# Two projection stages: values' products moved between those of queries and keys, transfers of rows and attention in quarters, the first loads for the attention spread over the entries

## The chip, the cores and the metric

One core of a Trainium2 chip. The time is device microseconds of one execution, the median of three runs. The engines are named as in the profile: PE is the matrix engine and PEld its weight loads, DVE, ACT and POOL compute, SP only issues transfers. POOL issues some transfers too, on a queue of its own.

## The reference

Two layers of graph attention over eight entries of 1024 nodes with 384 features and 12 heads of 32:

```
h = relu(layernorm(x))
x = x + att0(h)     # q, k, v = h@Wq+bq, h@Wk+bk, h@Wv+bv; scores/sqrt(32) + beta*adj, masked where adj <= 0; softmax; @v
h = relu(layernorm(x))
x = x + att1(h)     # q, k, v = h@Wq.T, h@Wk.T, h@Wv.T+bv; scores*384**-0.5 + adj; softmax; @v; then @Wo.T + bo
```

All in float32. To keep that precision a product is made of parts: each operand is split into a high part, rounded to float32r (the type that PE is given), and a low part, the rest; three passes (high x high, high x low, low x high) over three blocks of 128 features are nine matmuls.

## The kernel before

It runs in stages, with a barrier between them: the first projections (`project`, layer 0), the first attention (`attend`), the second projections (layer 1), the second attention, a guard that runs only for rows of a certain kind, and `finish` with the output product. The change lies in `project` alone, but for one list of semaphores in `Shared`.

`project` goes over the eight entries. For each it makes 12 products of queries and keys ("units" u: queries or keys, three groups of 128 features, two halves of 512 columns) and 8 products of values (tiles t of 128 nodes). A product takes one of the entry's 20 slots; its result goes to one of four PSUM banks, by slot. Entry 0 makes values first, in slots 0 to 7, and then queries and keys; all other entries queries and keys in slots 0 to 11 and then values.

All engines follow the same slots, each with its instructions written out in order:

- PE (`multiply_qk`, `multiply_v`, both through `product`, L608) waits until the unit four slots before has left its bank (`unit_ready`).
- ACT (`qk_high`, L415 in layer 0, L417 in layer 1) copies a unit of queries or keys out as its high part, DVE (`qk_low`, L513) writes the low part. Two units make a pair, 1 MB, in `parts`, which has room for two pairs; ACT therefore waits on `qk_stored` until the pair before the last is stored.
- DVE (`v_ready`, L505) copies values out with their bias into one of two halves of `v_out`, each stored when it is full.
- SP stores a pair after its second unit (`store_qk`, L287) and values by halves (`store_v`, L292), in order, each after a wait for `unit_ready`.

In the same slots the next entry is prepared, by slot numbers that don't ask which product stands there (`looks`, `moments_at`, `norms`, `turns`, `lows`). From entry 1 on these are: slots 0 to 7, a tile's statistics on DVE (`look`, L463), in layer 1 after PE has turned a tile of the attention's result (`turn_att`, L592) and DVE has added it to x (L461); slot 8, the variance and its root; slots 9 to 16, `normalise` (L481); slots 11 to 18, PE turns a normalised tile (`turn_h`, L601) and ACT makes its high part (`relu_high`, L400); slots 12 to 19, DVE its low part (`relu_low`, L490). PE turns tile t only when the low part of tile t - 2 is made, since `turn_ps` has two halves. DVE does the low part of a turned tile after the values of its slot, and before the low part of that slot's queries or keys.

Transfers around it. POOL's queue carries x for the entry after next (`load_x`, 1.5 MB in one transfer, after the entry's rows have all been normalised: `x_free`), in layer 1 also the next entry's attention (`load_att`, two transfers, 1 MB and 0.5 MB, after all eight tiles have been turned) and the sum x1 (`store_x1`, 1.5 MB, after all eight additions). In layer 0 POOL also makes the attention's first bias tiles (`make_bias`: three operations on 128 x 1024, L178 to L182) from adjacency tiles that SP loads, one an entry in entries 1 to 5 and the last three at the end of entry 6.

SP also loads what the following attention needs first, the first group's queries and keys, in 16 transfers of 128 KB each (`load_queries`, four for each of four pieces of columns; `load_keys`, four for each of four heads). In layer 0 all 32 are issued in entry 6 between its last store of keys and the three adjacency tiles, and values of that entry are stored after them. In layer 1 the queries stand in entry 6, the keys after entry 7's last store of keys, since `parts` lies where the keys go.

At the start, layer 0, SP loads both halves of x, the identity and then the values' weights; DVE's order is variance, low part of the values' weights (`weights_low`), inverse, `normalise` of tiles 0 and 1. PE turns two tiles ahead of the first product.

Before the second attention POOL clears the semaphores of the first projections and the first attention, some fifty, then sets a tile to zero that DVE waits for.

The lines on which two pairs and one transfer at a time rest:

```python
act.wait_ge(qk_stored[k % 2], 16 * (e * (QK // 4) + k // 2 + 1))
...
pool.wait_ge(att_turned, NT * (e + 1))
load_att(e + 1)
store_x1(e)
```

Of the kernel before, what the change touches and what calls it, by code (L numbers as in the profile page):

```python
# [10 lines left out]
P = 128  # L11
# [68 lines left out]
class Shared:  # L80


    def __init__(self, nc, ctx):
# [18 lines left out]
        self.att_loaded = m.sem("att_loaded")  # L102
        self.last_w_loaded = m.sem("last_w_loaded")
# [81 lines left out]
def project(nc, layer, shared, x_in, adj_in, ident_in, beta_in, weights_in, biases_in, scratch, out_stored):  # L185
# [8 lines left out]
    ODD_TILES = NT - KD  # L194
    bq_in, bk_in, bv_in = biases_in
    with ExitStack() as ctx:
# [29 lines left out]
        x_loaded = [m.sem(f"x_loaded{i}") for i in range(2)]  # L226
        v_bias_loaded = m.sem("v_bias_loaded")
        x_free = m.sem("x_free")
        if layer == 0:
            qk_bias_loaded = m.sem("qk_bias_loaded")  # L230
            scaled = m.sem("scaled")
        else:
            att_loaded = m.sem("att_loaded")
# [19 lines left out]

        def slot_of_qk(e, u):
            return u + NT if e == 0 else u

        def slot_of_v(e, t):
            return t if e == 0 else t + QK
# [25 lines left out]
        def _(sp):  # L284
# [13 lines left out]
            if layer == 0:  # L298
                for half in range(2):
                    load_first_rows(sp, shared, first_x, x_in, half)  # L300
                sp.dma_start(ident[:], ident_in).then_inc(shared.ident_loaded, 16)
                load_weights(sp, shared, 0, weights_in, V_FIRST[0])
# [8 lines left out]
            for e in range(B):  # L311
                if e == 0:
                    for half in range(2):
                        store_v(e, half)
# [3 lines left out]
                for k in range(QK // 2):  # L318
                    store_qk(e, k)
                    if 1 <= e <= ODD_TILES and k == 1:  # L320
                        load_adj(e - 1)
                if e == B - 2:

                    for i in range(2):
                        sp.wait_ge(qk_stored[i], 16 * (QK // 4 + 1))
                    for c in range(CHUNKS):
                        load_queries(sp, shared, scratch, 0, c)
                if e == B - (2 if layer == 0 else 1):
                    for i in range(2):
                        sp.wait_ge(qk_stored[i], 16 * (QK // 4 * (e + 1) + 1))  # L330
                    for j in range(HG):
                        load_keys(sp, shared, scratch, 0, j)
                if e == B - 2:

                    sp.wait_ge(x_free, NT * B)
                    if layer == 1:
                        sp.wait_ge(x1_stored, 16 * B)
                    for q in range(ODD_TILES, NT):
                        load_adj(q)
                if e:  # L340
                    for half in range(2):
                        store_v(e, half)

        @block.gpsimd
        def _(pool):
            def load_att(e):
                slots = scratch.o[e * (KD * CHUNKS) + LATE:(e + 1) * (KD * CHUNKS) + LATE]
                pool.dma_start(att_pair, slots[0:2 * CHUNKS].rearrange("s p n -> p s n")).then_inc(att_loaded, 16)
                pool.dma_start(att_last, slots[2 * CHUNKS:].rearrange("s p n -> p s n")).then_inc(att_loaded, 16)

            def load_x(e):
                pool.dma_start(xs[e % 2], x_in[e].rearrange("(t p) d -> p t d", p=P)).then_inc(x_loaded[e % 2], 16)

            def store_x1(e):
                pool.wait_ge(x_added, NT * (e + 1))
                pool.dma_start(scratch.x1[e].rearrange("(t p) d -> p t d", p=P), xs[e % 2]).then_inc(x1_stored, 16)
# [4 lines left out]
            if layer == 0:  # L361
# [3 lines left out]
                load_x(1)  # L365
                pool.wait_ge(shared.beta_loaded, 16)
                for e in range(B):
                    if e + 2 < B:
                        pool.wait_ge(x_free, NT * (e + 1))
                        load_x(e + 2)  # L370
# [4 lines left out]
            else:  # L375
                load_x(1)
# [3 lines left out]
                for e in range(B):  # L380
                    if e + 1 < B:
                        pool.wait_ge(att_turned, NT * (e + 1))
                        load_att(e + 1)
                    store_x1(e)
                    if e + 2 < B:
                        pool.wait_ge(x1_stored, 16 * (e + 1))
                        pool.wait_ge(x_free, NT * (e + 1))
                        load_x(e + 2)
                pool.wait_ge(x1_stored, 16 * B)

        @block.scalar
        def _(act):
# [47 lines left out]
            for e in range(B):  # L440
                for slot in range(ENTRY_SLOTS):
                    u = slot - slot_of_qk(e, 0)
                    if 0 <= u < QK:
                        qk_high(e, u)
# [7 lines left out]
        def _(dve):  # L452
            def look(e, t):
# [3 lines left out]
                elif t == 0:  # L457
                    dve.wait_ge(x_loaded[e % 2], 16 * ((e + 1) // 2))
# [21 lines left out]
            def normalise(e, t):  # L480
                nc.vector.tensor_scalar(h[:, t], xs[e % 2][:, t], moments[:, t, 0:1], rstd[:, t:t + 1], ALU.subtract, ALU.mult).then_inc(h_ready, 1)  # L481
                if t == NT - 1:

                    dve.wait_ge(h_ready, (e + 1) * NT)
                    dve.nop().then_inc(x_free, NT)
# [44 lines left out]
            normalise(0, 3)  # L530
            look(0, 5)
            relu_low(0, 2)
# [28 lines left out]
            for e in range(B):  # L561
                for slot in range(NT if e == 0 else 0, ENTRY_SLOTS):
                    t, u = slot - slot_of_v(e, 0), slot - slot_of_qk(e, 0)
                    if e and 0 <= t < NT:
                        v_ready(e, t)
# [971 lines left out]
```

## Time and profile before

| | |
|---|---|
| median of 3 runs | 3754.16 us (3753.15 to 3755.98) |
| profiled execution | 3757.65 us, span 3755.8 us |
| mean granted clock of PE | 0.986 of full speed |
| first projections | 0 to 354 us: PE busy 329.0 us, 241 GB/s |
| second projections | 1780 to 2190 us: PE busy 366.9 us, 257 GB/s |

The two attentions fill most of the rest, with PE busy at 9 tenths and more in nearly every slice of the page; the output product takes the last 120 us. Busy time of PE says little by itself, since a wait for results hides between products; the timeline of PE shows where it stood idle, with the engine whose result ended the wait in brackets. Times in a timeline count from the start of the span.

### The profile page before, as it was taken

How to read it: one execution, taken by the hardware profiler on the slowest of the kernel's cores; microseconds unless marked ns; L12 is line 12 of the kernel's file. 1: busy time of each engine (PE TensorE's matmuls, PEld its weight loads, DVE VectorE, ACT ScalarE, POOL GpSimd, SP SyncE). 2: the span in 40 equal slices, each digit the busy share in tenths (PEclk: the TensorE clock that was granted, in tenths of full speed). 3: DMA queues.
4: the chain of work that ended last, by engine and by line, in shares of the span. 5: the costliest groups of instructions: out<-in, count | busy, mean ns of one | idle time of the engine just before them, and what ended most of it. 6: DMA issues, size and time to landing. Idle time of an engine off the chain costs nothing. (4 is left out here: it accounts for less than half of the span.)

```text
span 3755.8 us, 87023 instructions
## 1 busy us (share of the span) xinstructions
PE 3640.1 (97%) x31680; PEld 2887.9 (77%) x31680; DVE 3157.6 (84%) x5863; ACT 2929.7 (78%) x5373; POOL 734.7 (20%) x298
## 2 busy tenths in 40 slices
PE   8998999999999999999889999999999999999978
PEld 6887777777777777777777877777777777777768
DVE  6665999999999999998655579999999999999965
ACT  3233999999999999998222269999999999999951
POOL 1223445352617171600000000000000000000026
PEclk9999999999999999999899999999999999999989
DMA  6666435353434444442777744444343435343428
GB/s 241 238 232 225 142 97 149 89 151 102 144 104 132 131 120 136 115 125 70 251 263 264 262 156 133 122 125 140 114 133 105 140 101 152 92 149 93 140 93 288
DMA packets 336753, 569.16 MB, mean 152 GB/s; under 512 B 59025, under 2 KB 242290, under 8 KB 336338
## 3 DMA queue, kind: packets, MB, share of 16 engines
q1 hardware_dynamic: 325330, 518.01, 44.1%
q0 software_dynamic: 11008, 45.62, 3.7%
q8 instruction: 261, 4.28, 0.5%
q14 instruction: 154, 1.26, 0.1%
HBM read 386.47 MB, written 176.95 MB: 150 GB/s over the span
## 5 line engine op out<-in xcount | busy, mean ns | idle before, releaser
L888 DVE CUSTOM_DVE_ANT_0 rows_attend<-s_ps_attend,bias_shared 128x1024 f32<-128x1024 f32 x1536 | 1842.0, 1218 | 53.4 <-PE s_ps_attend L961 4.0
L852 ACT ACTIVATE rows_attend<-rows_attend,neg_max_attend 128x1024 f32<-128x1024 f32 x1536 | 1785.0, 1162 | 4.4 <-DVE neg_max_attend L888 4.4
L974 PEld LDWEIGHTS t_ps_attend<-ident_shared,rows_attend 128*128 128x128 f32 x12288 | 1403.8, 141 | 324.7 <-ACT rows_attend L852 162.6
L974 PE MATMUL t_ps_attend<-ident_shared,rows_attend 128*128 128x128 f32 x12288 | 1617.2, 274 | 4.5 <-ACT rows_attend L852 2.0
L733 ACT COPY probs_attend<-t_ps_attend 128x512 f32<-128x512 f32 x1920 | 1119.8, 584 | 126.4 <-PE t_ps_attend L974 125.4
L961 PE MATMUL s_ps_attend<-k_st_shared,q_st_shared 128*128 128x512 f32 x3072 | 1089.3, 436 | 8.0 <-DVE neg_max_attend L888 4.7
L733 DVE COPY probs_attend<-t_ps_attend 128x512 f32<-128x512 f32 x1152 | 792.0, 688 | 138.1 <-PE t_ps_attend L974 137.2
L988 PE MATMUL o_ps_attend<-probs_attend,v_attend 128*32 128x256 f32 x12288 | 742.2, 382 | 2.1 <-DVE out_t_attend L902 2.1
L988 PEld LDWEIGHTS o_ps_attend<-probs_attend,v_attend 128*32 128x32 f32 x12288 | 360.9, 109 | 337.0 <-issue 139.6
L961 PEld LDWEIGHTS s_ps_attend<-k_st_shared,q_st_shared 128*128 128x128 f32 x3072 | 465.0, 191 | 10.7 <-issue 9.2
L608 PE MATMUL unit_ps_project<-h_t_project,w_parts_project 128*128 128x512 f32 x1728 | 421.4, 399 | 5.8 <-DVE bias_shared L513 5.8
L178 POOL TENSOR_SCALAR mask_shared<-bias_shared 128x1024 f32<-128x1024 f32 x64 | 232.8, 3637 | 842.0 <-issue 388.5
L608 PEld LDWEIGHTS unit_ps_project<-h_t_project,w_parts_project 128*128 128x128 f32 x1728 | 322.1, 190 | 74.5 <-DVE bias_shared L513 6.3
L1434 POOL TENSOR_TENSOR bias_shared<-bias_shared 128x384 f32<-128x384 f32 x64 | 79.1, 1270 | 1480.3 <-POOLq L1016 1440.0
L852 ACT ACTIVATION_READ_ACCUMULATOR rows_attend<-rows_attend,neg_max_attend 128x1 f32 x1536 | 306.2, 199 | 0.0
L608 PE MATMUL unit_ps_project<-w_parts_project,h_t_project 128*128 128x384 f32 x1152 | 244.2, 360 | 1.2 <-issue 1.2
L180 POOL TENSOR_SCALAR bias_shared<-bias_shared,beta_shared 128x1024 f32<-128x1024 f32 x64 | 237.5, 3710 | 6.2
L417 ACT ACTIVATE k_st_shared<-unit_ps_project 128x512 fp32r<-128x512 f32 x96 | 56.5, 597 | 209.8 <-PE unit_ps_project L608 141.0
L608 PEld LDWEIGHTS unit_ps_project<-w_parts_project,h_t_project 128*128 128x128 f32 x1152 | 210.0, 200 | 2.7 <-issue 2.5
L415 ACT ACTIVATE bias_shared<-unit_ps_project,qk_bias_project 128x512 fp32r<-128x512 f32 x96 | 65.3, 687 | 156.3 <-PE unit_ps_project L608 111.9
L400 ACT ACTIVATE h_t_project<-turn_ps_project 128x384 fp32r<-128x384 f32 x128 | 61.9, 492 | 159.7 <-PE turn_ps_project L601 159.2
L182 POOL TENSOR_TENSOR bias_shared<-bias_shared,mask_shared 128x1024 f32<-128x1024 f32 x64 | 153.3, 2396 | 5.3
(50 smaller groups left out, 1321.1 us busy)
## 6 DMA issues: line engine op xcount, KB each, us to landing
q_st_shared<-q_parts SPq DMA_DIRECT2D x768, 128.0 KB, 3.1
k_st_shared<-k_parts SPq DMA_DIRECT2D x768, 128.0 KB, 2.7
bias_shared<-in_adj SPq DMA_DIRECT2D x128, 512.0 KB, 7.1
q_parts<-bias_shared SPq DMA_DIRECT2D x24, 1024.0 KB, 4.6
k_parts<-bias_shared SPq DMA_DIRECT2D x24, 1024.0 KB, 4.0
v_attend<-v_rows SPq DMA_DIRECT2D x48, 512.0 KB, 4.0
divisor_attend<-inverse_sums SPq DMA_DIRECT2D x768, 32.0 KB, 1.9
attended_t<-out_t_attend SPq DMA_DIRECT2D x192, 128.0 KB, 1.7
```

The source lines that it names most:

```text
L178: nc.gpsimd.tensor_scalar(shared.mask[:, k % 2], into, 0.0, MASKED, ALU.is_le, ALU.mult).then_inc(shared.masked, 1)
L180: nc.gpsimd.tensor_scalar(into, into, 0.0, shared.beta[:, 0:1], ALU.max, ALU.mult).then_inc(shared.scaled, 1)
L182: nc.gpsimd.tensor_tensor(into, into, shared.mask[:, k % 2], ALU.add).then_inc(shared.bias_ready, 1)
L415: nc.scalar.activation(high, unit_ps[:, slot % BANKS], ACT.Identity, bias=qk_bias[:, tensor, fg:fg + 1]).then_inc(high_ready, 1)
L608: last = nc.tensor.matmul(out, stationary(s, c), moving(v, c), start=(k == 0), stop=(k == len(passes) - 1))
L733: return engine_copy(probs[:, t // CT % 2, t // QT % HG, keys, t % QT * P:(t % QT + 1) * P], t_ps[:, (2 * n + half) % T_BANKS].rearrange(" ...
L852: nc.scalar.activation(rows[:, n % 4], rows[:, n % 4], ACT.Exp, bias=neg_max[:, n // TILES % 2, t:t + 1], scale=-1.0, accum_out=row_sums[: ...
L888: nc.vector.tensor_tensor_reduce(out=rows[:, n % 4], in0=s_ps[:, n % 2], in1=shared.bias_of(layer, b)[:, q], scale=-1.0, scalar=BIG, op0=A ...
L961: last = nc.tensor.matmul(s_ps[:, n % 2, half * HALF:(half + 1) * HALF], q_st[:, j, q * P:(q + 1) * P], k_st[:, j, half * HALF:(half + 1) ...
L974: last = nc.tensor.transpose(t_ps[:, (2 * n + half) % T_BANKS, k * P:(k + 1) * P], rows[:, n % 4, half * HALF + k * P:half * HALF + (k + 1 ...
L988: last = nc.tensor.matmul(o_ps[j * HD:(j + 1) * HD, 0:CHUNK], v[:, r % 2, kt, j * HD:(j + 1) * HD], probs[:, d % 2, j, kt], start=(kt == 0 ...
L1434: nc.gpsimd.tensor_tensor(xs[i][:, t], xs[i][:, t], bo, ALU.add).then_inc(biased, 1)
```

## The change

In `project`: entries 1 to 6 mix the products, two of queries or keys and then one of values (two at the end of each half of the entry). Entry 0 keeps values first, entry 7 queries and keys first. What prepares the next entry keeps its slot numbers. The stores follow the new order, each pair and each half when it is done.

```diff
+        queries_keys = [("qk", u) for u in range(QK)]
+        values = [("v", t) for t in range(NT)]
+        mixed = []
+        for third in range(2):
+            for k, count in enumerate((1, 1, 2)):
+                pair, first = third * KD + k, third * (NT // 2) + k
+                mixed += queries_keys[2 * pair:2 * pair + 2] + values[first:first + count]
+        orders = [values + queries_keys] + [mixed] * (B - 2) + [queries_keys + values]
```

SP's loop follows `orders[e]`; the queries' pieces go to entries 1 to 4, in layer 0 the keys' pieces to entries 3 to 6, each after a store. Entry 1 opens with a wait for all of entry 0's stores.

```diff
                 if e == 1:
                     sp.wait_ge(w_low_ready, 3)
+                    for i in range(2):
+                        sp.wait_ge(qk_stored[i], 16 * (QK // 4 + 1))
+                for kind, n in orders[e]:
+                    if kind == "v":
+                        if n % (NT // 2) == NT // 2 - 1:
+                            store_v(e, n // (NT // 2))
+                        continue
...
+                    if k == 2 and layer == 0 and B - 1 - HG <= e < B - 1:
+                        load_keys(sp, shared, scratch, 0, e - (B - 1 - HG))
+                    if k == 4 and 1 <= e <= CHUNKS:
+                        load_queries(sp, shared, scratch, 0, e - 1)
```

POOL's transfers become quarters (two tiles of rows, one of the four pieces of attention in two transfers), each waiting only for its own tiles (`load_x` now for `h_ready` of its two). From the third on, attention comes in with the rows, from slot 10 of the entry before on.

```diff
+            def load_att(e, c):
+                slots = scratch.o[e * (KD * CHUNKS) + LATE:(e + 1) * (KD * CHUNKS) + LATE].rearrange("s p n -> p s n")
+                pool.wait_ge(att_turned, NT * (e - 1) + (c + 1) * QT)
+                pool.dma_start(att_pair[:, c:2 * CHUNKS:CHUNKS], slots[:, c:2 * CHUNKS:CHUNKS]).then_inc(att_loaded[c], 16)
+                pool.dma_start(att_last[:, c], slots[:, 2 * CHUNKS + c]).then_inc(att_loaded[c], 16)
...
                 for e in range(B):
+                    for i in range(PIECES):
+                        store_x1(e, i)
+                        if e < 2 and e + 1 < B:
+                            load_att(e + 1, i)
                     if e + 2 < B:
+                        pool.wait_ge(x1_stored, 16 * PIECES * (e + 1))
+                    for i in range(PIECES):
+                        if e >= 2 and e + 1 < B:
+                            pool.wait_ge(unit_done, (e - 1) * ENTRY_SLOTS + ENTRY_SLOTS // 2 + 2 * i)
+                            load_att(e + 1, i)
+                        if e + 2 < B:
+                            load_x(e + 2, i)
```

`x_free` and DVE's no-operation behind it are gone, `h_ready` takes its place; the two semaphores for rows move to `Shared`, so three fewer are cleared before the second attention.

Start of both layers: the second half of x is loaded after the values' weights and the identity (layer 0), DVE makes the weights' low part after `normalise` of tiles 0 and 1, PE turns three tiles ahead of the first product and the fourth behind it.

```diff
             variance(0, 0)
-            weights_low(0)
             invert(0, 0)
             normalise(0, 0)
             normalise(0, 1)
+            weights_low(0)
             relu_low(0, 0)
...
-            turn_h(0, 0)
-            turn_h(0, 1)
+            for t in range(3):
+                turn_h(0, t)
```

## Rows read from the trace of the kernel before

**Rows 1.** Waits, 1700 to 2300 us: who waited for whom, total, times, longest.

```profile
ACT k_st_shared L417 <- DMA k_parts<-k_st_shared: 51.3, 7, 9.5
PE turn_ps_project L601 <- DVE h_t_project L490: 26.1, 6, 6.1
DVE maybe_zero_attend L924 <- POOL inverse_attend L837: 4.2, 1, 4.2
```

**Rows 2.** Timelines of POOL, then ACT: start us, us, operation, count [idle before].

```profile
1874.53 0.90 POOL L356 DMA_DIRECT2D x_between<-bias_shared  x1
...
1885.80 1.09 ACT L417 ACTIVATE k_st_shared<-unit_ps_project 128x512 fp32r<-128x512 f32 x2 [8.38 <-DMA k_parts<-k_st_shared]
```

**Rows 3.** Windows: stretch, busy PE, PEld, DVE, ACT, POOL, PEclk, DMA share, GB/s.

```profile
1880.00:1885.00 5.00, 4.82 (x29) 4.23 (x27) 0.00 (x0) 0.00 (x0) 0.00 (x0) 1.00 1.02 420
...
1890.00:1895.00 5.00, 5.00 (x24) 4.87 (x23) 2.16 (x5) 0.98 (x2) 0.00 (x0) 0.69 0.34 138
```

**Rows 4.** DMA, 1850 to 2150 us: all queues; issues, KB each, us to landing.

```profile
DMA packets 23650, 78.38 MB, mean 261 GB/s; under 512 B 1449, under 2 KB 3673, under 8 KB 23633
...
k_parts<-k_st_shared SPq DMA_DIRECT2D x20, 1024.0 KB, 9.3
```

**Rows 5.** Waits, 0 to 400 us.

```profile
PE unit_ps_project L608 <- DVE bias_shared L513: 5.8, 1, 5.8
```

**Rows 6.** Timeline of PE, first projections.

```profile
14.58 3.22 PE L608 MATMUL unit_ps_project<-w_parts_project,h_t_project 128*128 128x384 f32 x9 [0.58 <-issue]
...
24.27 0.55 PE L601 MATMUL turn_ps_project<-ident_shared,h_project 128*128 128x128 f32 x3 [1.99 <-DVE h_project L481]
...
33.72 12.45 PE L608 MATMUL unit_ps_project<-h_t_project,w_parts_project 128*128 128x512 f32 x54
...
61.03 25.34 PE L608 MATMUL unit_ps_project<-h_t_project,w_parts_project 128*128 128x512 f32 x108
...
106.27 24.69 PE L608 MATMUL unit_ps_project<-h_t_project,w_parts_project 128*128 128x512 f32 x108
130.80 0.49 PE L601 MATMUL turn_ps_project<-ident_shared,h_project 128*128 128x128 f32 x3
...
307.25 16.97 PE L608 MATMUL unit_ps_project<-h_t_project,w_parts_project 128*128 128x512 f32 x72
...
339.94 12.83 PE L608 MATMUL unit_ps_project<-w_parts_project,h_t_project 128*128 128x384 f32 x72
```

**Rows 7.** Timeline of PE, second projections.

```profile
1814.39 2.24 PE L608 MATMUL unit_ps_project<-h_t_project,w_parts_project 128*128 128x512 f32 x9
...
1852.96 2.35 PE L608 MATMUL unit_ps_project<-h_t_project,w_parts_project 128*128 128x512 f32 x9
...
1902.75 2.25 PE L608 MATMUL unit_ps_project<-h_t_project,w_parts_project 128*128 128x512 f32 x9
...
1930.19 0.49 PE L601 MATMUL turn_ps_project<-ident_shared,h_project 128*128 128x128 f32 x3
...
2147.67 25.36 PE L608 MATMUL unit_ps_project<-h_t_project,w_parts_project 128*128 128x512 f32 x108
2172.87 12.84 PE L608 MATMUL unit_ps_project<-w_parts_project,h_t_project 128*128 128x384 f32 x72
```

**Rows 8.** Timelines of SP, then POOL, around the first projections' last entry.

```profile
294.08 8.94 SPq L151 DMA_DIRECT2D q_st_shared<-q_parts  x16
...
311.93 1.37 SPq L296 DMA_DIRECT2D bias_shared<-in_adj  x3
...
347.25 2.39 POOL L182 TENSOR_TENSOR bias_shared<-bias_shared,mask_shared 128x1024 f32<-128x1024 f32 x1
```

**Rows 9.** Timeline of all engines, the program's first 15 us.

```profile
7.73 0.20 ACT L396 ACTIVATE std_project<-var_project 128x4 f32<-128x4 f32 x1 [5.68 <-DVE var_project L471]
...
10.38 1.36 DVE L496 SCALAR_TENSOR_TENSOR w_parts_project<-bias_shared,w_parts_project 128x1152 fp32r<-128x1152 f32 x1 [2.69 <-ACT w_parts_project L405]
...
11.86 0.87 DVE L481 TENSOR_SCALAR h_project<-x_project,moments_project,rstd_project 128x384 f32<-128x384 f32 x2
```

More of the change, by code:

```diff
@@ L102, in __init__ @@
         self.att_loaded = m.sem("att_loaded")
+        self.rows_loaded = [m.sem(f"rows_loaded{i}") for i in range(2)]
         self.last_w_loaded = m.sem("last_w_loaded")
@@ L224, in project @@
         unit_ps = m.ps("unit_ps", [P, BANKS, HALF])
-        x_loaded = [m.sem(f"x_loaded{i}") for i in range(2)]
+        x_loaded = shared.rows_loaded
         v_bias_loaded = m.sem("v_bias_loaded")
-        x_free = m.sem("x_free")
         if layer == 0:
@@ L232, in project @@
         else:
-            att_loaded = m.sem("att_loaded")
+            att_loaded = [m.sem(f"att_loaded{c}") for c in range(CHUNKS)]
             att_turned = m.sem("att_turned")
@@ L333, in _ @@
                 if e == B - 2:
-                    sp.wait_ge(x_free, NT * B)
+                    sp.wait_ge(h_ready, NT * B)
                     if layer == 1:
-                        sp.wait_ge(x1_stored, 16 * B)
+                        sp.wait_ge(x1_stored, 16 * PIECES * B)
                     for q in range(ODD_TILES, NT):
                         load_adj(q)
-                if e:
-                    for half in range(2):
-                        store_v(e, half)
         @block.gpsimd
@@ L375, in _ @@
             else:
-                load_x(1)
+                for i in range(PIECES):
+                    load_x(1, i)
                 for i in range(2):
@@ L440, in _ @@
             for e in range(B):
[L441 to L444, printed above, removed]
+                for slot, (kind, n) in enumerate(orders[e]):
+                    if kind == "qk":
+                        qk_high(e, n)
                     if e + 1 < B:
@@ L561, in _ @@
             for e in range(B):
[L562 to L565, printed above, removed]
+                for slot, (kind, n) in enumerate(orders[e]):
+                    if e == 0 and kind == "v":
+                        continue
+                    if kind == "v":
+                        v_ready(e, n)
                     if e + 1 < B:
@@ L584, in turn_att @@
                     pe.wait_ge(shared.att_loaded, 32)
[L585 to L586 removed]
+                elif e and t % QT == 0:
+                    pe.wait_ge(att_loaded[t // QT], 32 * e)
                 if e * NT + t >= 2:
@@ L643, in _ @@
                     turn_att(0, t + 6)
-                if t + 2 < NT:
+                if t == 0:
+                    turn_h(0, 3)
+                elif t >= 2 and t + 2 < NT:
                     turn_h(0, t + 2)
             for e in range(B):
-                for slot in range(NT if e == 0 else 0, ENTRY_SLOTS):
-                    t, u = slot - slot_of_v(e, 0), slot - slot_of_qk(e, 0)
-                    if 0 <= u < QK:
-                        multiply_qk(e, u)
-                    if e and 0 <= t < NT:
-                        multiply_v(e, t)
+                for slot, (kind, n) in enumerate(orders[e]):
+                    if e == 0 and kind == "v":
+                        continue
+                    if kind == "qk":
+                        multiply_qk(e, n)
+                    else:
+                        multiply_v(e, n)
                     if e + 1 < B:
```

83 lines of the change are left out of this document (34 added, 49 removed).

## The prediction

> **What bounds the kernel now.** Part 1 of the page puts PE far ahead, so a wait counts here only where PE stands still. The chain of waits is no help: it is followed back only into the closing output product, far behind the projections. So I read the waits over each of the two projection stages, then PE's timeline there, then ACT, POOL and the windows round one stall.
>
> In the second projections PE's largest wait is for DVE's low part of a turned tile: 26.1 us, six times, once in each of entries 1 to 6 [rows 1]. DVE is not slow: it stands behind ACT, which waits 51.3 us for stores of keys' parts [rows 1]. One case: POOL issues 1.5 MB of attention and 1.5 MB of rows in one go, the last of three transfers at 1874.53 us; then ACT idles 8.38 us until a store of keys lands [rows 2], DVE and ACT do nothing for 5 us while the DMA engines are full at 420 GB/s, and PE runs dry and afterwards shows a granted clock of 0.69, a mean between its levels of 0.5 (1.2 GHz) and 1.0 (2.4 GHz) [rows 3]. So the stage has enough bandwidth on average (261 GB/s [rows 4]) and too much at one moment, when two buffers for the parts leave little slack.
>
> In the first projections the entries 2 to 6 run clean. What is lost is at the start, in entry 1 and in entry 7, where PE stands 5.8 us [rows 5] behind stores queued after 32 loads for the attention.
>
> **What a clean entry costs.** First projections, five entries: (307.25 - 106.27) / 5 = 40.20 us [rows 6]. In the second, eight turned attention tiles come on top; the twelve products with them take 1930.19 - 1902.75 = 27.44 us [rows 7] against 130.80 - 106.27 = 24.53 us without [rows 6], so 2.91 us, and a clean entry is 43.11 us. A product of queries or keys is then 27.44 / 12 = 2.29 us of PE, one of values (40.20 - 24.53) / 8 = 1.96 us.
>
> **The change, part by part.**
>
> 1. Mixed order and quarters, entries 1 to 6 of the second projections. They last 2147.67 - 1852.96 = 294.71 us [rows 7]; six clean ones would be 258.66. To win: 36.05 us (26.1 us of standing, the rest the low clock behind it). Does the change take it all? Now ACT may write a pair's buffer again three products later, and the store may take 3 x 2.29 - 1.3 = 5.6 us (1.3 us for the two parts themselves); it takes 9.3 us at the median [rows 4]. Mixed, five slots at least lie between, three of queries or keys and two of values: 3 x 2.29 + 2 x 1.96 - 1.3 = 9.5 us, mostly three of values, 11.4 us. So today's median landing would nearly pass even with the bursts left in. The quarters take them out: rows go out in slots 1 to 7, attention and next rows come in from slot 10 on. PE also has four banks, so it feels a late store only some slots after ACT. I take the whole 36.05; bounds 18 (half stays) and 36.05.
>    The move of values itself changes no instruction count. Whether alternating costs PE something shows at the one change-over without a turn: twelve products from 2147.67, values from 2172.87, no idle between [rows 7]. I take 0.
>    POOL's issues grow from 4 to 16 an entry; one is 0.90 us [rows 2], so 14.4 us of an entry of 43.1, on an engine that does nothing else there: 0. Its new waits hold only its own later transfers, which have ten slots until they are needed. The dropped no-operation on DVE: 0.
>
> 2. Entry 0 of the second projections keeps its order (values first), with the transfers in quarters. From its first product of queries to entry 1: 1852.96 - 1814.39 = 38.57 us [rows 7]; clean it would be the first stage's 61.03 - 33.72 = 27.31 [rows 6] plus 2.91, so 8.35 to win. The 3 MB still come, but from slot 8 on in four steps rather than in one at the end. I take 7.0; bounds 3 and 8.35.
>
> 3. Entry 1 of the first projections: 106.27 - 61.03 = 45.24 us against 40.20 [rows 6], 5.0 to win. Same cause, same remedy: 5.0; bounds 2.5 and 5.0.
>
> 4. First loads a piece an entry. Entry 7 lasts 339.94 + 12.83 - 307.25 = 45.52 us [rows 6]; its twin in the second stage, with no keys loaded ahead of it, 2172.87 + 12.84 - 2147.67 = 38.04 [rows 7]. To win: 7.5 us. A piece in an earlier entry is 4 issues, 8.94 / 16 x 4 = 2.2 us of SP [rows 8], in a gap of two slots: 0. SP's new wait in entry 1, for all of entry 0's stores, holds that entry's first store by at most 1 us: covered by the 9.5 us above. What is late next: POOL's bias. Three tiles, loaded at 311.93, end at 349.64 [rows 8], 37.7 us after issue; the issue moves from 4.7 to about 1.5 us after the entry's start, so POOL ends 39.2 us into an entry of 38.0 if the tiles land as late as now, and sooner in the thinner queue. I take 0; bounds 0 and 1.2 us lost. So 7.5; bounds 0 and 7.5, as three tiles of bias still go ahead of this entry's stores.
>
> 5. Start of the first projections. Normalising stands at 11.86 behind DVE's low part of the weights at 10.38, and that behind ACT's copy; std is done at 7.93 [rows 9]. With values' weights loaded before the rows' second half and the low part moved back, normalising starts near 8.2, and the low part at 9.1, after std and a copy of 1.16 us. Then follow 1.35 us of low part, the low part of the first tile, a third tile normalised and turned before the first product: that starts near 12.0 instead of 14.58 [rows 6]. The second wait, 1.99 us before 24.27 [rows 6], shrinks by about 1.1, since the third turn no longer queues behind a product. 3.6 us; bounds 1.2 and 5.
>
> 6. Start of the second projections: the same reorder, but the weights are there already, and the first product does not move; the wait for the fifth tile shrinks by about 1.5, and some slow clock behind it. 2.0; bounds 0 and 3.
>
> 7. Three semaphores fewer to clear before the second attention, whose first tile waits 4.2 us on POOL for all of them and a memset [rows 1]: about 50 clears, 0.2 us.
>
> Sum: 36.05 + 7.0 + 5.0 + 7.5 + 3.6 + 2.0 + 0.2 = 61.4 us. The profiled execution took 3757.65 us and would take 3696.3; it lies 3.5 above the median of the runs, 3754.16, which becomes 3692.8, so 3693.
>
> A rule speaks against the quarters. The rows show 420 GB/s with transfers of 0.5 to 1.5 MB in flight together [rows 3]. The Trainium skill, "DMA: Bandwidth & Descriptors", section "Bandwidth", says to batch transfers to 1 MiB or more for three quarters of peak; these become 128 to 384 KB. If pieces overlap as the larger ones do, the sum stands; if each ran at its own low efficiency, rival C is what would follow.
>
> **The rivals.**
>
> A. Late stores stay in part: spread transfers still meet the stores, SP's loads of queries (1 KB rows) crowd slots 14 to 17, and half of what steps 1 to 3 give stays lost. For it: the mixed entry moves 78.38 MB / 6 = 13.1 MB [rows 4] in 43.1 us, 303 GB/s, 72% of 420. Against it: a slack of 9.5 us and more. 24 us less won: 3717.
>
> B. SP's pieces or the bias on POOL hold the last entry of the first stage after all, and entry 0 of the second keeps its stall: step 4 gives nothing, step 2 its lower bound, and the bias comes 1.2 us late: 7.5 + 4.0 + 1.2 = 12.7 less won, 3705.5. For it: stores behind a crowd is what entry 7 shows now. Against it: the crowd is 1.5 MB, no longer 5.5. It lies within the forecast's bounds and widens them.
>
> C. The other side: the smaller pieces pull the mean rate down and DMA becomes the bound of the mixed entries. The nearest rows: sixteen 128 KB loads in 8.94 us of issue [rows 8], 235 GB/s. If all 13.1 MB ran so, an entry would last 55.7 us against 49.1 now: 39.6 lost instead of 36.05 won. Steps 2 and 3 fall with it, the others still give 13.3: 3754.2 + 39.6 - 13.3 = 3780. The change is slower from an entry of 49.1 + 13.3 / 6 = 51.3 us on, that is below 255 GB/s, about today's mean rate. Against it: each piece has rows as long as before, so packets do not shrink, several pieces are in flight at once, and 420 GB/s was reached in just such a mix.
>
> D. The stores are not the cause, and the change misses it: were DVE's own work the limit, PE would keep standing, and steps 1 to 3 give nothing: 3741. Against it: 0.00 us of DVE and ACT in the stalled window [rows 3].
>
> **How the numbers follow.** Forecast (steps as taken, with B's spread): 0.80, own range 3684 to 3707. A: 0.13, at 3717, from 3707 to 3730. C: 0.04, at 3780. D or another cause that leaves the waits: 0.03, at 3741, a third of it within 0.2% of before. The lower end takes the upper bounds of steps 2, 5 and 6 (3.8 us), 1.4 us for the runs' spread and some 4 us for what no row prices; the upper reaches into A, to 3720, and leaves out some 0.12. About 0.2% (7.5 us) is what a measurement tells from no change: faster 0.95, same 0.01, slower 0.04.
>
> **What would show it.** Step 1: entries of about 43 us in PE's timeline of the second stage, PE's wait for DVE's low part below 5 us, ACT's wait for stores of parts near 0, the windows above 290 GB/s with none at 0.00 for DVE. Step 2: entry 0 near 31 us from its first product of queries. Steps 3 and 4: entries 1 and 7 of the first stage near 40 and 38 us, POOL's last bias before PE's last product. Step 5: the first product near 12 us. The prediction is wrong if PE still waits in most mixed entries, or if the windows stay near 261 GB/s with entries near 49 us: then A or C holds.

## The result

The changed kernel takes 3696.85 us (median of 4 runs, 3695.68 to 3699.74), the kernel before, run beside it, 3754.22. The ratio is 0.9848, 95% interval 0.9831 to 0.9865. The forecast was 3693 us, 4 us too low, within its range of 3684 to 3720.

Waits of the changed kernel, 1700 to 2300 us, the three that answer to [rows 1]; columns as there:

```profile
ACT k_st_shared L444 <- DMA q_parts<-k_st_shared: 12.0, 4, 4.1
...
ACT k_st_shared L444 <- DMA k_parts<-k_st_shared: 3.9, 2, 2.3
...
PE turn_ps_project L624 <- DVE h_project L507: 5.1, 5, 1.4
```

ACT's wait for keys' stores has gone from 51.3 us to 3.9, and PE's 26.1 us behind DVE's low part is not there any more; the 5.1 us belong to the start of the stage and to entry 0. The windows of the second stage, columns as in [rows 3]; the first is the whole of entries 1 to 6:

```profile
1834.00:2091.00 257.00, 257.00 (x1370) 224.78 (x1369) 171.77 (x372) 65.43 (x128) 54.55 (x80) 1.00 0.83 298
1880.00:1885.00 5.00, 5.00 (x29) 4.40 (x28) 4.29 (x9) 0.60 (x1) 0.73 (x1) 1.00 0.67 256
```

PE is busy for all of 257 us, at a granted clock of 1.00. DMA, 1850 to 2150 us, as in [rows 4]:

```profile
DMA packets 28513, 86.38 MB, mean 288 GB/s; under 512 B 2864, under 2 KB 6032, under 8 KB 28493
...
k_parts<-k_st_shared SPq DMA_DIRECT2D x21, 1024.0 KB, 6.5
...
bias_shared<-in_x POOLq DMA_DIRECT2D x16, 384.0 KB, 7.0
mask_shared<-attended_t POOLq DMA_DIRECT2D x20, 256.0 KB, 5.1
```

A store of keys lands after 6.5 us instead of 9.3.

Timeline of PE, first and then second projections, the products with which the start, the entries and the last values begin; it answers to [rows 6, 7]:

```profile
11.82 3.12 PE L631 MATMUL unit_ps_project<-w_parts_project,h_t_project 128*128 128x384 f32 x9
...
28.89 12.45 PE L631 MATMUL unit_ps_project<-h_t_project,w_parts_project 128*128 128x512 f32 x54
...
56.20 4.43 PE L631 MATMUL unit_ps_project<-h_t_project,w_parts_project 128*128 128x512 f32 x18
...
97.98 4.25 PE L631 MATMUL unit_ps_project<-h_t_project,w_parts_project 128*128 128x512 f32 x18
...
304.35 25.36 PE L631 MATMUL unit_ps_project<-h_t_project,w_parts_project 128*128 128x512 f32 x108
329.55 12.84 PE L631 MATMUL unit_ps_project<-w_parts_project,h_t_project 128*128 128x384 f32 x72
...
1801.61 2.24 PE L631 MATMUL unit_ps_project<-h_t_project,w_parts_project 128*128 128x512 f32 x9
...
1833.81 2.35 PE L631 MATMUL unit_ps_project<-h_t_project,w_parts_project 128*128 128x512 f32 x9
...
2090.82 25.36 PE L631 MATMUL unit_ps_project<-h_t_project,w_parts_project 128*128 128x512 f32 x108
```

PE's first instruction of the second stage, before and then after, from which the stage's start is counted:

```profile
1782.28 0.41 PE L592 MATMUL att_ps_project<-ident_shared,mask_shared 128*128 128x128 f32 x2 [3.26 <-PEq L666]
...
1773.91 0.66 PE L615 MATMUL att_ps_project<-ident_shared,mask_shared 128*128 128x128 f32 x2 [3.53 <-PEq L693]
```

From these and [rows 6, 7] comes the account of the two profiled executions (us, entries from first product to first product):

| part | before | after | gain | forecast |
|---|---|---|---|---|
| first stage, start to first product of queries | 33.72 | 28.89 | 4.83 | 3.6 |
| its entry 0 | 27.31 | 27.31 | 0 | 0 |
| its entry 1 | 45.24 | 41.78 | 3.46 | 5.0 |
| its entries 2 to 6 | 200.98 | 206.37 | **-5.39** | 0 |
| its entry 7 | 45.52 | 38.04 | 7.48 | 7.5 |
| from its last product to the first score | 1.60 | 2.55 | -0.95 | 0 |
| second stage, start to first product of queries | 32.11 | 27.70 | 4.41 | 2.0 |
| its entry 0 | 38.57 | 32.20 | 6.37 | 7.0 |
| its entries 1 to 6 | 294.71 | 257.01 | 37.70 | 36.05 |
| the attentions and the finish | | | 4.03 | 0.2 |

The sum is 61.9 us, and 3757.65 - 3695.68 = 61.97. The last row is the rest: code that the change leaves alone but for three semaphores fewer to clear; what shortened it is not known. The medians lie only 57.4 us apart: before's profiled execution was 3.4 us above its median, this one 1.2 below. The bold row is the surprise: five clean entries have become slower.

### The profile page after: what moved, and what is told of

It is laid out like the page before. It is cut to its first block and busy times, and to the rows that moved or that the text cites. A ratio compares the mean times of both kernels' runs of the same rounds, so it can differ in the third digit from the quotient of the medians.

```text
span 3693.8 us, 87148 instructions
## 1 busy us (share of the span) xinstructions
PE 3620.0 (98%) x31680; PEld 2871.6 (78%) x31680; DVE 3159.3 (86%) x5863; ACT 2928.6 (79%) x5373; POOL 802.3 (22%) x406
## 5 line engine op out<-in xcount | busy, mean ns | idle before, releaser
L631 PE MATMUL unit_ps_project<-h_t_project,w_parts_project 128*128 128x512 f32 x1728 | 429.3, 398 | 0.0
L181 POOL TENSOR_SCALAR bias_shared<-bias_shared,beta_shared 128x1024 f32<-128x1024 f32 x64 | 237.3, 3708 | 6.2
L631 PE MATMUL unit_ps_project<-w_parts_project,h_t_project 128*128 128x384 f32 x1152 | 227.2, 345 | 0.0
L631 PEld LDWEIGHTS unit_ps_project<-w_parts_project,h_t_project 128*128 128x128 f32 x1152 | 200.7, 190 | 2.3 <-issue 0.6
L535 DVE SCALAR_TENSOR_TENSOR bias_shared<-unit_ps_project,qk_bias_project,bias_shared 128x512 fp32r<-128x512 f32 x96 | 71.9, 750 | 88.5 <-ACT bias_shared L442 88.5
```

Of the source, the lines that this page charges most:

```text
L181: nc.gpsimd.tensor_scalar(into, into, 0.0, shared.beta[:, 0:1], ALU.max, ALU.mult).then_inc(shared.scaled, 1)
L535: nc.vector.scalar_tensor_tensor(parts[:, k % 2, 1, columns], unit_ps[:, slot_of_qk(e, u) % BANKS], qk_bias[:, tensor, fg:fg + 1] if layer ...
L631: last = nc.tensor.matmul(out, stationary(s, c), moving(v, c), start=(k == 0), stop=(k == len(passes) - 1))
```

## Why five clean entries became slower

Timeline of the changed kernel, all engines, in entry 1 of the first projections:

```profile
77.95 3.71 POOL L181 TENSOR_SCALAR bias_shared<-bias_shared,beta_shared 128x1024 f32<-128x1024 f32 x1
...
78.86 0.47 DVE L507 TENSOR_SCALAR h_project<-x_project,moments_project,rstd_project 128x384 f32<-128x384 f32 x1
...
81.74 2.39 POOL L183 TENSOR_TENSOR bias_shared<-bias_shared,mask_shared 128x1024 f32<-128x1024 f32 x1
...
81.95 2.41 DVE L507 TENSOR_SCALAR h_project<-x_project,moments_project,rstd_project 128x384 f32<-128x384 f32 x1
...
84.97 0.52 PE L624 MATMUL turn_ps_project<-ident_shared,h_project 128*128 128x128 f32 x3 [1.11 <-DVE h_t_project L512]
```

A `normalise` takes DVE 0.47 us. The one that begins while POOL adds the mask to a bias tile (its third operation, 81.74 to 84.13) takes 2.41 us and ends at 84.36, just behind it; PE then stands 1.11 us for the low part queued behind it on DVE. Over the first 350 us, PE has this wait five times, 5.9 us in all, once in each entry in which POOL makes a bias tile; entry 6, without one, lasts 39.95 us. The wait, before and then after:

```profile
PE turn_ps_project L601 <- DVE h_t_project L490: 2.9, 1, 2.9
...
PE turn_ps_project L624 <- DVE h_t_project L512: 5.9, 5, 1.3
```

The Trainium skill, "SBUF — State Buffer", section "Who interferes with whom", says that a VectorE instruction in one of its two-port modes and a GpSimd instruction lock each other out of a shared port pair for a whole instruction. Whether `normalise` is in such a mode no row shows. If it is, the two rows at 81 us agree, and the row at 78.86 does not: POOL's multiplication L181 was running from 77.95 to 81.66, and the `normalise` inside it took its 0.47 us. In the changed kernel all five that met POOL's operation on two tensors took 2.37 to 2.57 us, all fifteen that met its two operations with a scalar 0.54 us at most (in the kernel before, single ones of the latter took up to 0.96). So here it was the operation on two tensors that held DVE; why that one, no run shows.

Was this there before? Yes: the same line had single instances up to 2.25 us in the kernel before, but among eight products of values in a row; PE's waits for the low part came to 2.9 us there, in one place (the first row above). In the mixed order it lies between products of queries and keys, with another slot's low part behind it. That is a theory until the bias is moved.

**Late bias.** POOL waits for the entry's last product before it makes the tile, so that it runs in the next entry's first slots, when DVE normalises nothing.

```diff
                     if 1 <= e <= ODD_TILES:
+                        pool.wait_ge(unit_done, (e + 1) * ENTRY_SLOTS)
                         make_bias(nc, pool, shared, 0, e - 1)
```

> The changed kernel with one line more: in the first projections POOL's bias operations for the tile of entry e wait until entry e + 1 starts, where DVE does no normalising. Theory (POOL's third operation holds DVE's normalising of slot 12 for 2.4 us): every normalising of that stage after the start takes about 0.47 us, entries 1 to 5 last about 40.2 us instead of 41.4 to 41.9, some 7 us less than the changed kernel, about 3690 us. Rival 1 (the mixed order itself is too tight in the first stage): entries stay at 41.6 us, 3697. Rival 2 (the hold only moves to other DVE operations in slots 0 to 5, with PE waiting there): 3695 to 3700.

Measured: 3688.57 us (3688.26 to 3690.04), ratio 0.9829 (0.9816 to 0.9842). `normalise` over the first 350 us, a row for each of the two buffers of rows: count, then shortest, median and longest in ns, first in the changed kernel:

```profile
L507 DVE TENSOR_SCALAR h_project<-x_project,moments_project,rstd_project x32: 464/473/2507, 8.2 to 257.3; 128x384 f32<-128x384 f32 x32
L507 DVE TENSOR_SCALAR h_project<-bias_shared,moments_project,rstd_project x32: 464/474/2570, 40.4 to 297.3; 128x384 f32<-128x384 f32 x32
```

and with the late bias:

```profile
L508 DVE TENSOR_SCALAR h_project<-x_project,moments_project,rstd_project x32: 463/473/481, 8.2 to 250.3; 128x384 f32<-128x384 f32 x32
L508 DVE TENSOR_SCALAR h_project<-bias_shared,moments_project,rstd_project x32: 470/472/604, 40.4 to 290.3; 128x384 f32<-128x384 f32 x32
```

The long ones are gone, entries 1 to 5 take 40.5, 40.0, 40.4, 40.0 and 40.4 us, and the first attention begins 7.9 us earlier (337.03 against 344.94). Of these, 7.0 us are the entries; the other 0.95 is the table's row on the first score, which is POOL's too (see step 4 below). The cause is shown, and this is the fastest version: 8 us under the changed kernel.

## Which part took the stall out: order or quarters?

**The order alone.** `PIECES = 1`, attention and rows in whole transfers at their old places; the mixed order, the first loads a piece an entry and the new start stay.

```diff
-    PIECES = 4
+    PIECES = 1
...
+                    if e + 1 < B:
+                        load_att(e + 1)
+                    store_x1(e, 0)
+                    if e + 2 < B:
+                        pool.wait_ge(x1_stored, 16 * (e + 1))
+                        load_x(e + 2, 0)
```

> The changed kernel with the transfers of rows and attention whole again, at their old places; only the order of products is mixed. Theory of the prediction (the slack of 9.5 us does most of it): mixed entries of the second stage at 43 to 44 us, entry 0 of the second stage back at 38.6 us, so 3697 + 6 to 14 = 3703 to 3711. Rival (the quarters do it, the order little): entries at 46 to 49 us, 3718 to 3735.

Measured: 3699.19 us (3698.53 to 3700.65). Entries 1 to 6 of the second stage take 43.0 us each at the mean, near the changed kernel's 42.8; entry 0, whose order is the old one, is back at 38.3 us.

**The quarters alone.** The products in the old order.

```diff
-        orders = [values + queries_keys] + [mixed] * (B - 2) + [queries_keys + values]
+        orders = [values + queries_keys] + [queries_keys + values] * (B - 1)
```

> The changed kernel with the old order of products in all entries; only transfers in quarters, first loads spread and the new start. Theory: with 5.6 us for a store and stores landing in 5 to 6 us when transfers are spread, about half of the gain of entries 1 to 6 is lost: entries of the second stage near 46 us, 3697 + 18 - 7 (the bias operations then meet no tight place) = about 3708. Rival (the quarters alone do it): entries at 43 us, 3690. Other rival (the order alone does it): entries at 49 us, 3726.

Measured: 3691.52 us (3691.31 to 3691.77). The expectation missed: nothing of the stall is back (entries of 42.6 to 43.3 us), and the kernel is 5.3 us faster than with the mixed order, as the long `normalise` again falls among values (first-stage entries 1 to 5: 39.9 to 40.5 us).

**Neither.** Both edits above, old order and whole transfers; only the new start and the spread first loads stay.

> The old order of the products and whole transfers at their old places, on top of the changed kernel; only the new start and the first loads a piece an entry stay. Each of the two others alone took the stall out of entries 1 to 6 of the second projections (3699.2 us with the order alone, 3691.5 us with the quarters alone). If the stall is the meeting of burst and stores, and either cure suffices, both undone bring it back: entries 1 to 6 near 49.1 us, entry 0 near 38.6 us, entry 1 of the first projections near 45 us. From the run with quarters alone that is 3691.5 + 6 x (49.1 - 42.7) + 6.3 + 5 = 3741 us. The rival, that something else in the change (the spread first loads, the new start of the stage) took part of it out, gives entries of 46 us or less and 3720 us.

Measured: 3737.85 us (3736.76 to 3740.52), near the 3741 expected; six entries take 2131.50 - 1833.86 = 297.6 us, 49.6 each. What is left of the gain, 3753.80 - 3737.85 = 16.0 us, is about the two starts and entry 7, which in this run's trace are 3.77, 4.02 and 7.48 us shorter than before, 15.3 in all.

Waits of ACT for stored pairs, 1700 to 2300 us, with the order alone:

```profile
ACT k_st_shared L436 <- DMA q_parts<-k_st_shared: 31.8, 9, 8.7
ACT k_st_shared L436 <- DMA k_parts<-k_st_shared: 19.9, 6, 4.3
```

with the quarters alone:

```profile
ACT k_st_shared L444 <- DMA q_parts<-k_st_shared: 39.0, 16, 4.1
ACT k_st_shared L444 <- DMA k_parts<-k_st_shared: 15.5, 8, 2.5
```

and with neither, with PE's wait that goes with it:

```profile
ACT k_st_shared L436 <- DMA k_parts<-k_st_shared: 52.7, 7, 9.3
ACT k_st_shared L436 <- DMA q_parts<-k_st_shared: 21.6, 6, 8.3
...
PE turn_ps_project L616 <- DVE h_t_project L504: 27.4, 6, 5.8
```

The totals tell little: ACT waits 51.7, 54.5 and 74.3 us for pairs in the three kernels. The longest single wait tells more: in both kernels with one remedy, keys' stores hold ACT at most 4.3 us (the 8.7 us for queries with the order alone lie in entry 0, which is not mixed), and PE's wait for the low part comes to 0.6 us at most; without a remedy it is 9.3 us, and PE runs dry six times. So four banks cover some 4 us of ACT's lateness and not 9, an estimate from these waits. The order gives more time to a store, the quarters make the stores land sooner, and either is enough. The two are not quite apart: stores of keys land after 11.1 us at the median with neither, after 5.3 with the quarters alone, and after 6.8 with the order alone, which spreads the stores themselves.

**Late bias in the old order.** The edits of the late bias and of the quarters alone, together. If the order is only a second remedy, the fast version without it should stand a held POOL as well.

> The old order with quarters, and POOL's bias of an entry only behind the last product of that entry. Theory: in the old order the normalising that POOL holds (2.3 us at most there too) lies among products of values, where PE does not wait for it, so nothing is left to win: 3691 us, entries 2 to 6 of the first projections near 40 us as without the wait. Rival: the order's own 2.9 us against the mixed order with late bias (3688.6 us) is POOL's: 3688.6 us.

Measured: 3703.25 us (3702.33 to 3705.96), 11.7 us slower than the old order without the wait, which neither theory had. Timeline of POOL, then its transfers of rows (KB each, median us to landing), then ACT's longest wait, in entry 3 of the first stage:

```profile
146.58 2.40 POOL L183 TENSOR_TENSOR bias_shared<-bias_shared,mask_shared 128x1024 f32<-128x1024 f32 x1
148.92 2.93 POOL L371 DMA_DIRECT2D bias_shared<-in_x  x4
...
bias_shared<-in_x POOLq DMA_DIRECT2D x4, 384.0 KB, 10.0
...
ACT bias_shared L443 <- DMA q_parts<-bias_shared: 9.0, 2, 7.1
```

The late bias stands in front of the rows on POOL, so all four quarters go out together, among the stores of queries and keys: a burst of 1.5 MB again, and ACT waits 7.1 us at once in this entry, which takes 44.3 us instead of 40.5. Entries 2 to 6 lose 12.0 us in all, and the first score is at 350.50 instead of 338.43. POOL holds nothing on DVE here: no `normalise` over 0.6 us is left. With the mixed order the same four in one go (at 146.76 us in the run of the late bias) cost nothing, its entry 3 takes 40.4 us. So the mixed order is no dead weight: it is what lets transfers come at a bad time.

## The other parts alone

**First loads together.** All 32 at the end of entry 6 again, in the mixed order (queries in both stages, keys in the first).

```diff
-                    if k == 2 and layer == 0 and B - 1 - HG <= e < B - 1:
-                        load_keys(sp, shared, scratch, 0, e - (B - 1 - HG))
-                    if k == 4 and 1 <= e <= CHUNKS:
-                        load_queries(sp, shared, scratch, 0, e - 1)
...
                 if e == B - 2:
+                    for c in range(CHUNKS):
+                        load_queries(sp, shared, scratch, 0, c)
+                    if layer == 0:
+                        for j in range(HG):
+                            load_keys(sp, shared, scratch, 0, j)
```

> The changed kernel with the attention's first 32 loads issued together again, in the first stage at the end of entry 6. Theory: entry 7 of the first stage stands behind them again, 45.5 us instead of 38.0, about 3704 us. Rival (the loads are hidden anyway, as the stores now lie behind less): 3697.

Measured: 3723.80 us (3721.43 to 3724.69), 27 us over the changed kernel and far from the expectation. The wait of ACT and of POOL between 250 and 400 us, columns as in [rows 1]:

```profile
POOL mask_shared L179 <- DMA bias_shared<-in_adj: 80.4, 1, 80.4
...
ACT bias_shared L443 <- DMA q_parts<-bias_shared: 26.9, 3, 22.4
```

and three windows, columns as in [rows 3]:

```profile
320.00:325.00 5.00, 1.81 (x8) 1.13 (x6) 0.00 (x0) 0.00 (x0) 0.00 (x0) 1.00 1.04 230
325.00:330.00 5.00, 0.00 (x0) 0.00 (x0) 0.00 (x0) 0.00 (x0) 0.00 (x0) 0.64 1.04 220
330.00:335.00 5.00, 0.00 (x0) 0.00 (x0) 0.00 (x0) 0.00 (x0) 3.53 (x1) 0.50 1.03 416
```

The DMA engines are full with small pieces (230 GB/s at a share of 1.04; of 3210 packets from 310 to 332 us 2366 are under 2 KB), the stores of entry 7 wait behind them, ACT 22.4 us, PE 16.3, and PE's granted clock has then fallen to 0.50, 1.2 GHz. Entry 7 takes 348.98 + 12.84 - 304.85 = 56.97 us instead of 38.04, and the first score is at 364.26 instead of 344.94: 19.3 us, 18.9 of them entry 7's. The three adjacency tiles come behind the crowd as well, so that POOL's last bias ends only 0.4 us before PE's last product. The queries alone make the second stage's entry 7 slower by 7.7 us (45.72 instead of 38.04), which it was not in the kernel before.

Why more than the kernel before lost? There eight products of values lay between these loads and entry 7's first pair; in the mixed order queries and keys run nearly to the entry's end.

**First loads together, old order.** The same loads behind entry 6's last product of queries and keys, which leaves those eight products.

```diff
-        orders = [values + queries_keys] + [mixed] * (B - 2) + [queries_keys + values]
+        orders = [values + queries_keys] + [queries_keys + values] * (B - 1)
...
+                    if k == 5 and e == B - 2:
+                        for c in range(CHUNKS):
+                            load_queries(sp, shared, scratch, 0, c)
+                        if layer == 0:
+                            for j in range(HG):
+                                load_keys(sp, shared, scratch, 0, j)
```

> The old order with quarters, and the 32 first loads together again, right behind entry 6's last product of queries and keys, as in the kernel before. With the mixed order the same loads together cost 27 us (3723.8 us). Theory: that was the order's doing, as queries and keys there run to the entry's end, so that the loads have only some two slots ahead of entry 7's first store; in the old order eight products of values (15.7 us) lie between. Then only what the kernel before lost comes back: 3691.5 + 7.5 = 3699 us, entry 7 of the first projections near 45.5 us and of the second near 38. Rival, the loads cost the same wherever the order puts them: 3691.5 + 27 = 3718 us, entry 7 near 53 and 47 us.

Measured: 3701.74 us (3699.59 to 3702.60), 10 us over the old order with spread loads; entry 7 takes 331.05 + 12.83 - 297.16 = 46.7 us. The first theory is near. So the spread of the first loads is worth 10 us in the old order and 27 in the new one: the mixed order needs it.

**The old start.** Order of the first loads, of DVE's first work and of the first turns as before.

```diff
             variance(0, 0)
+            weights_low(0)
             invert(0, 0)
             normalise(0, 0)
             normalise(0, 1)
-            weights_low(0)
...
-            for t in range(3):
-                turn_h(0, t)
+            turn_h(0, 0)
+            turn_h(0, 1)
```

> The changed kernel with the old start in both stages: rows' second half ahead of the values' weights, the weights' low part ahead of normalising, two tiles turned ahead. Theory: the first product of queries comes 4.8 us later in the first stage and 4.4 us later in the second, 3697 + 9 = 3706 us. Rival (the second stage's earlier start has another cause): 4.8 us in the first stage alone, 3702.

Measured: 3704.89 us (3702.34 to 3709.16), 8.0 us over the changed kernel. In its trace the two starts take 33.81 and 31.49 us, 4.9 and 3.8 us more than in the changed kernel. As expected, in both stages. The start of the changed kernel, timeline of ACT and DVE, answers to [rows 9]:

```profile
7.70 0.20 ACT L423 ACTIVATE std_project<-var_project 128x4 f32<-128x4 f32 x1 [5.66 <-DVE var_project L497]
7.81 1.15 ACT L432 ACTIVATE w_parts_project<-bias_shared 128x1152 fp32r<-128x1152 f32 x1
...
8.15 0.87 DVE L507 TENSOR_SCALAR h_project<-x_project,moments_project,rstd_project 128x384 f32<-128x384 f32 x2
...
8.99 1.36 DVE L518 SCALAR_TENSOR_TENSOR w_parts_project<-bias_shared,w_parts_project 128x1152 fp32r<-128x1152 f32 x1
```

**Attention of entry 2 later.** In entry 0 of the second stage 2 us are still lost. Perhaps the attention of entry 2 comes in too early: it is moved from among the stores of rows in slots 8 to 11 of entry 0 to its slot 10 on, as for all later entries.

```diff
-                        if e < 2 and e + 1 < B:
+                        if e < 1 and e + 1 < B:
                             load_att(e + 1, i)
...
-                        if e >= 2 and e + 1 < B:
+                        if e >= 1 and e + 1 < B:
```

> The changed kernel with the attention of entry 2 loaded from slot 10 of entry 0 on, as for all later entries, instead of with the stores of rows in slots 8 to 11. Theory (in entry 0 of the second stage 3 MB still meet the first stores): ACT's waits of 4 us for stores shrink, entry 0 lasts 30.5 us from its first product of queries instead of 32.2, about 3695 us. Rival (the rows alone are enough to hold the stores, or the attention then comes late for entry 1): 32 us or more, 3697 or more.

Measured: 3695.26 us (3693.68 to 3697.52), 1.6 us under the changed kernel, with runs that overlap (from 3695.68 there), and entry 0 takes 31.84 us instead of 32.20, not the 30.5 expected. Together with the late bias it takes 3690.65 us (3689.73 to 3693.10), 2 us more than the late bias alone, so the two gains do not add:

> The changed kernel with both edits, bias operations at the start of the next entry and the attention of entry 2 later. Theory: the gains add, 7 + 2 = 9 us less than the changed kernel, about 3688 us. Rival: one of the two gives nothing, 3690 to 3695.

The windows of the changed kernel show what entry 0 meets:

```profile
1815.00:1820.00 5.00, 3.58 (x20) 2.67 (x19) 3.41 (x17) 2.06 (x5) 1.33 (x3) 1.00 1.01 378
1820.00:1825.00 5.00, 5.00 (x26) 4.12 (x25) 1.83 (x5) 1.32 (x3) 1.43 (x2) 1.00 1.04 405
```

The DMA engines are full there even in quarters, ACT waits twice some 4 us for stores of queries, and PE loses 1.42 us. Which of these transfers would have to move stays open.

## Why the prediction came out as it did

- The forecast of the total is nearer than its terms. In the table 9.1 us were won beyond it (the two starts 3.6, entries 1 to 6 of the second stage 1.7, the attentions and the finish 3.8) and 8.5 lost against it (entry 1 1.5, entries 2 to 6 5.4, the first score 1.0, entry 0 0.6). That these cancel is luck. The 4 us that the median lies above the forecast are the offset: the forecast gave the changed kernel's profiled execution 3.5 us over its median, as before, and it lay 1.2 below.
- Main cause, right: a burst from POOL against the stores of pairs. With neither remedy the six entries are back at 49.6 us. That excludes D; C would have needed entries over 51.3 us, and they take 42.84 at 298 GB/s; A would have needed half of the standing to stay, and PE is busy for all of the 257 us.
- Step 1, its size near (36.05 forecast and its upper bound, 37.70 measured, as an entry takes 42.84 us and not the 43.11 worked out for a clean one), its price wrong. "POOL ... 0" and "I take 0" for alternating looked at PE and at POOL's issues. They left out POOL's bias in the first stage: it held `normalise` before too, but in the mixed order that delays low parts that PE needs at once. It cost 5.4 us in entries 2 to 6 and 1.5 of step 3's 5.0 in entry 1; the late bias gave these 7 us back. This is the step that failed.
- Step 1, its reasons: it guessed that the slack of 9.5 us "would nearly pass even with the bursts left in". It passes wholly, and so do the quarters without the slack, which the expectation of the old order still denied. The moved values, then, win nothing in the second stage that the quarters don't. The issue of a quarter takes POOL 0.72 to 0.77 us, not the 0.90 assumed; that changes nothing.
- Step 2: 6.37 of 7.0, in its bounds.
- Step 4: 7.48 of 7.5 in entry 7. For POOL's bias it took 0, with a bound of 1.2 us lost, and 0.95 were lost. POOL's last bias ends at 342.12, only 0.27 us before PE's last product, and the first score comes 2.82 us behind the bias:

```profile
339.72 2.40 POOL L183 TENSOR_TENSOR bias_shared<-bias_shared,mask_shared 128x1024 f32<-128x1024 f32 x1
...
344.94 1.33 PE L988 MATMUL s_ps_attend<-k_st_shared,q_st_shared 128*128 128x512 f32 x4 [2.55 <-PEq L198]
```

  It comes 2.81 to 2.83 us behind the bias too in the old order, with the first loads together in either order, with the old start and in the old order with late bias, where the bias ends 0.1 to 0.4 us before the last product. With the late bias alone, where it ends 1.6 us before, the score comes 1.60 us behind the product, as in the kernel before. So POOL is the last at the barrier in the changed kernel, and "before PE's last product" was too weak a sign. (With whole transfers and the mixed order, 0.28 us sufficed for 1.60; what makes POOL quicker there is open.) What the step did not see is that the mixed order alone would have made the crowd three times as dear, so that step 4 is worth 27 us in this kernel, not 7.5. B did not come: entry 7 is clean, though entry 0 keeps 2 us of its stall.
- Steps 5 and 6 were mis-sized: 4.83 for 3.6, inside its bounds, and 4.41 for 2.0, over its upper bound of 3. The other runs with the new start gave 3.8 to 4.8 and 3.3 to 4.1. The second's wait at its first turn with a late tile is 1.24 us now instead of 2.67, and the low clock that followed the old one is gone with it (a granted clock of 0.66 from 1803 to 1808 us before, of 1.00 from 1793 to 1797 us now).
- Step 7: nothing. DVE's wait for the tile set to zero is 4.2 us in both.
- The rule against the quarters (the Trainium skill, "DMA: Bandwidth & Descriptors", section "Bandwidth"): the trace does not bear it out for pieces that overlap. With those of 128 to 384 KB and the stores of 768 KB and 1 MB in flight together, entries 1 to 6 move 298 GB/s at a share of 0.83, and it is 405 GB/s where they pile up in entry 0. Rival C fell with that.

## What to carry to other kernels

When an order is changed to hide one engine's wait, list what each other engine runs in the slots that change, not only their total: here POOL, 22% busy, cost 7 us by meeting DVE at the wrong moment. A late store matters by its longest single wait against the buffers behind it, not by the sum of waits, and time for the store and a thinner queue are two cures of which one may do. Before two edits are priced apart, ask what each covers for the other: the same 32 loads cost 10 us in one order and 27 in the other.

## Unexpected on the hardware

POOL's addition of two tensors (128x1024, 2.39 us) held a DVE `normalise` of 0.47 us until it had ended (2.41 us), while POOL's operation with a scalar on the same tile (3.71 us) did not. When the 128 KB loads of queries and keys came together, the DMA engines were full at 230 GB/s (2366 of 3210 packets under 2 KB, 310 to 332 us), where other mixes of transfers reached 405 to 420.
